# Expert tiles of a mixture-of-experts stage: gate and up products computed transposed, with weights loaded tile by tile

### What is the reference?

```python
def _swiglu(x, gu_w, dn_w):
    gate, up = jnp.split(x @ gu_w, 2, axis=-1)
    gate = jnp.clip(gate, -10.0, 10.0)
    return jax.nn.silu(gate) * up @ dn_w
...
for e in range(E):
    out = out + comb[:, e:e + 1] * _swiglu(xn, gate_up_w[e], down_w[e])
```

### What does the change do?

Gate and up are computed with a 128 by 128 block of the tile's weights as the stationary operand and the transposed tokens as the moving one: eight matmuls of 128 columns in place of two of 512. The result has hidden units on partitions, so it is the stationary operand of the down product as it is; the four transpositions of `hid` on TensorE and their copy by ScalarE are left out. The gate and up weights are no longer loaded once (4,096 KB); the sync engine reads the tile's expert and loads 512 KB for each tile into a ring of four. On TensorE the down product of a tile comes in the third step after its token transposition, not the fourth. The order of VectorE's `step_m` is as it was.

```diff
@@ sync engine
+            def load_weights(t, u):
+                e = sp.value_load(expert_of[0:1, bass.ds(t, 1)], min_val=0, max_val=E - 1)
+                if not known(t) or t >= RING:
+                    sp.wait_ge(s_gu_ps, 2 * (t - RING) + 2)
+                sp.dma_start(gate_up[:, u, :], inp["gate_up"][:, bass.ds(e, 1), :].rearrange("p a f -> p (a f)")).then_inc(s_wt[u], 16)
...
                     load_tile(i, u)
+                    load_weights(i, u)
@@ ScalarE
-            def tile_hT(t, u):
-                act.wait_ge(s_hidT_ps, t + 1)
-                wait_past(act, s_y_ps, t - 1)
-                act.copy(hidT[:, u % 2, :, :], ps_nat[:, u % 2, :].rearrange("p (c t) -> p c t", c=4)).then_inc(s_hidT, 1)
@@ TensorE
-            def tile_gate_up(t, u, e):
+            def tile_gate_up(t, u):
                 pe.wait_ge(s_xgT, t + 1)
+                pe.wait_ge(s_wt[u], 4 * (t - u) + 16)
                 wait_past(pe, s_hid, t - 1)
                 for half in range(2):
-                    pe.matmul(ps_tr[:, 2 * (u % 2) + half, :], xgT[:, u, :],
-                              gate_up[:, bass.ds(e, 1), half * F:(half + 1) * F].rearrange("p a f -> p (a f)"),
-                              start=True, stop=True).then_inc(s_gu_ps, 1)
-
-            def tile_hid_transpose(t, u):
+                    for c in range(4):
+                        mm = pe.matmul(ps_tr[:, 2 * (u % 2) + half, c * P:(c + 1) * P],
+                                       gate_up[:, u, half * F + c * P:half * F + (c + 1) * P], xgT[:, u, :], start=True, stop=True)
+                    mm.then_inc(s_gu_ps, 1)
+
+            def tile_down(t, u, e):
                 pe.wait_ge(s_hid, t + 1)
-                wait_past(pe, s_hidT, t - 1)
-                for c in range(4):
-                    mm = pe.transpose(ps_nat[:, u % 2, c * P:(c + 1) * P], hid[:, u % 2, c * P:(c + 1) * P], ident[:])
-                mm.then_inc(s_hidT_ps, 1)
-
-            def tile_down(t, u, e):
-                pe.wait_ge(s_hidT, t + 1)
                 wait_past(pe, s_y, t)
                 for c in range(4):
-                    mm = pe.matmul(ps_out[:, 0, 0:128], hidT[:, u % 2, c, :],
+                    mm = pe.matmul(ps_out[:, 0, 0:128], hid[:, u % 2, c * P:(c + 1) * P],
                                    down[:, bass.ds(e, 1), c, :].rearrange("p a d -> p (a d)"), start=(c == 0), stop=(c == 3))
                 mm.then_inc(s_y_ps, 1)
...
             def step_m(i, u):
-                gate_up_now, down_now = not known(i) or 1 <= i <= TILES_RUN, not known(i) or 4 <= i <= TILES_RUN + 3
-                if gate_up_now:
-                    tile_gate_up(i - 1, (u - 1) % RING, coming[0] if u else expert(i - 1))
-
+                down_now = not known(i) or 3 <= i <= TILES_RUN + 2
                 if down_now:
-                    e_down = expert(i - 4)
-                coming[0] = expert(i) if u < RING - 1 and (not known(i) or i < TILES_RUN) else None
+                    e_down = expert(i - 3)
+                if not known(i) or 1 <= i <= TILES_RUN:
+                    tile_gate_up(i - 1, (u - 1) % RING)
                 if not known(i) or i < TILES_RUN:
                     tile_transpose(i, u)
-                if not known(i) or 3 <= i <= TILES_RUN + 2:
-                    tile_hid_transpose(i - 3, (u - 3) % RING)
                 if down_now:
-                    tile_down(i - 4, u, e_down)
+                    tile_down(i - 3, (u - 3) % RING, e_down)
@@ VectorE, tile_hidden
-                wait_past(dve, s_hidT_ps, t - 1)
+                wait_past(dve, s_y_ps, t - 1)
```

More of the change, by code:

```diff
@@ L170, in xattn_ffn_kernel @@
         hid = q_space[:, 2 * F:4 * F].rearrange("p (r f) -> p r f", r=2)
-        hidT = k_space[:, 0:8 * P].rearrange("p (r c t) -> p r c t", r=2, c=4)
         y_tile = sb("y_tile", [P, RING, P])
@@ L262, in xattn_ffn_kernel @@
         s_hid = sem("s_hid")
-        s_hidT_ps = sem("s_hidT_ps")
-        s_hidT = sem("s_hidT")
         s_y_ps = sem("s_y_ps")
@@ L267, in xattn_ffn_kernel @@
         s_xg = [sem(f"s_xg{u}") for u in range(RING)]
+        s_wt = [sem(f"s_wt{u}") for u in range(RING)]
         s_yst = [sem(f"s_yst{u}") for u in range(RING)]
@@ L336, in _ @@
                               (sh_down, "sh_down"), (before, "before"), (tile_no, "tile_no"),
-                              (first_rank, "first_rank"), (gate_up, "gate_up"), (down, "down")):
+                              (first_rank, "first_rank"), (down, "down")):
                 sp.dma_start(dst[:], inp[name]).then_inc(s_moe_in, 16)
@@ L569, in _ @@
             pipelined(act, step_a, B, 5)
-            act.wait_ge(s_moe_in, 16 * 10)
+            act.wait_ge(s_moe_in, 16 * 9)
             def copy_zT(b, u):
@@ L618, in step_m @@
                     tile_xT(i, u)
-                if not known(i) or 3 <= i <= TILES_RUN + 2:
-                    tile_hT(i - 3, (u - 3) % RING)
                 if not known(i) or 1 <= i <= TILES_RUN:
@@ L803, in _ @@
             pe.wait_ge(s_o, 6 * B)
-            pe.wait_ge(s_moe_in, 16 * 10)
+            pe.wait_ge(s_moe_in, 16 * 9)
             def transpose_z(b, u):
@@ L895, in tile_down @@
+                    mm.then_inc(s_gu_ps, 1)
+            def tile_down(t, u, e):
+                pe.wait_ge(s_hid, t + 1)
                 wait_past(pe, s_y, t)
                 for c in range(4):
-                    mm = pe.matmul(ps_out[:, 0, 0:128], hidT[:, u % 2, c, :],
+                    mm = pe.matmul(ps_out[:, 0, 0:128], hid[:, u % 2, c * P:(c + 1) * P],
                                    down[:, bass.ds(e, 1), c, :].rearrange("p a d -> p (a d)"), start=(c == 0), stop=(c == 3))
                 mm.then_inc(s_y_ps, 1)
-            coming = [None]
@@ L920, in _ @@
             pe.wait_ge(s_hid, TILES_RUN)
-            pe.wait_ge(s_hidT, TILES_RUN)
             pe.wait_ge(s_y, TILES_RUN)
@@ L1157, in _ @@
             link(dve.tensor_tensor(rstd[:], rstd[:], once[:], ALU.mult))
-            dve.wait_ge(s_moe_in, 16 * 10)
+            dve.wait_ge(s_moe_in, 16 * 9)
             def normalise_z(b, u):
```

### What does the profiler show before the change?

How to read it: one execution, slowest core, us unless ns; L and a number is a source line. 1 busy time by engine, 2 the same in 40 slices (tenths; PEclk the granted TensorE clock), 3 DMA queues, 4 the chain that set the end, 5 groups by cost and what they waited for, 6 DMA issues and landing times.

```text
span 1174.3 us, 23898 instructions
## 1 busy us (share of the span) xinstructions
PE 911.1 (78%) x6951; PEld 628.1 (53%) x6952; DVE 813.7 (69%) x1749; ACT 500.4 (43%) x1363; POOL 427.7 (36%) x434
## 2 busy tenths in 40 slices
PE   3999999986363199999997277777777777847776
PEld 2777777755232066666665145555545555535555
DVE  4899999987636054544453268878788787579996
ACT  3777777753110044444443133323333332226553
POOL 2211111102177500000001677666576343255554
PEclk9999999995585599999999579989999999869997
DMA  3000000560011111111111110000000000000000
GB/s 116 10 11 9 9 9 9 226 191 1 5 51 49 52 30 42 40 42 42 40 42 44 34 34 18 20 17 18 18 18 18 4 7 0 1 1 14 18 20 20
DMA packets 51198, 39.74 MB, mean 34 GB/s; under 512 B 7037, under 2 KB 47997, under 8 KB 50901
## 3 DMA queue, kind: packets, MB, share of 16 engines
q1 hardware_dynamic: 47061, 30.85, 8.4%
q0 software_dynamic: 4096, 8.40, 2.3%
HBM read 23.49 MB, written 15.73 MB: 33 GB/s over the span
## 4 chain that ended last, share of the span: by engine, by line
PE 50%; DVE 26%; issue 11%; POOL 7%; ACT 4%; DMA 1%; DVEq 1%; ACTq 0%; POOLq 0%
PE ps_tr L882 11%; PE ps_out L897 6%; PE ps_tr L748 6%; POOL sorted_x L438 5%; PE ps_tr L957 5%; DVE head_max L1379 5%; PE ps_nat L759 4%; PE ps_nat L983 3%; PE ps_out L769 3%; PE ps_tr L752 3%; PE ps_nat L890 3%; DVE shift_hi L1387 2%; DVE shift_lo L1389 2%; ACT gate_up L657 2%; DVE head_sum L1375 2%
## 5 line engine op out<-in xcount | busy, mean ns | idle before, releaser
L554 ACT ACTIVATE probs<-ps_tr,neg_max 128x128 f32<-128x128 f32 x512 | 139.8, 389 | 57.7 <-DVE neg_max L1127 43.7
L476 POOL TENSOR_TENSOR gate_up<-gate_up,head_sum 128x1280 f32<-128x1280 f32 x32 | 94.1, 2942 | 137.2 <-DVE head_sum L1375 137.2
L882 PE MATMUL ps_tr<-gate_up,xgT 128*128 x288 | 137.6, 601 | 2.1 <-ACT xgT L604 2.1
L448 POOL DMA_INDIRECT zn<-sorted_y,row x32 | 32.0, 999 | 245.8 <-DMA sorted_y<-y_tile 240.3
L657 ACT ACTIVATE gate_up<-ps_tr 128x1024 f32<-128x1024 f32 x64 | 65.5, 1024 | 121.1 <-PE ps_tr L957 121.1
L957 PE MATMUL ps_tr<-shift_hi,identb 128*128 128x512 bf16 x128 | 44.9, 437 | 76.9 <-DVE shift_lo L1389 76.9
L401 POOL TENSOR_TENSOR slotted<-kT,slot_mask 128x512 f32<-128x512 f32 x32 | 33.4, 1044 | 195.2 <-ACT kT L541 195.2
L1307 DVE COPY y_tile<-ps_out 128x128 f32<-128x128 f32 x72 | 21.0, 292 | 113.5 <-PE ps_out L897 113.5
L1127 DVE TENSOR_REDUCE neg_max<-ps_tr 128x4 f32<-128x512 f32 x128 | 82.1, 681 | 18.4 <-PE ps_tr L752 18.2
L604 ACT ACTIVATE xgT<-ps_in,beta,gamma 128x128 f32<-128x128 f32 x72 | 33.0, 458 | 144.9 <-PE ps_in L873 144.9
L1133 DVE COPY probs<-ps_nat 128x512 f32<-128x512 f32 x128 | 82.1, 682 | 4.8 <-PE ps_out L769 3.4
(11 more groups left out here) (215 smaller groups left out, 2084.5 us busy)
## 6 DMA issues: line engine op xcount, KB each, us to landing
sorted_x<-zeros SPq DMA_DIRECT2D x1, 4608.0 KB, 31.9
xg<-sorted_x SPq DMA_DIRECT2D x72, 64.0 KB, 1.8
sorted_y<-y_tile SPq DMA_DIRECT2D x72, 64.0 KB, 1.6
ctxT<-ctxT_dram SPq DMA_DIRECT2D x64, 64.0 KB, 1.8
gate_up<-gate_up_dram SPq DMA_DIRECT2D x1, 4096.0 KB
x_res<-x_dram SPq DMA_DIRECT2D x4, 512.0 KB, 5.8
down<-down_dram SPq DMA_DIRECT2D x1, 2048.0 KB
out_dram<-down SPq DMA_DIRECT2D x32, 64.0 KB, 1.5
```

The source lines that it names most:

```text
L476: pool.tensor_tensor(part, part, head_sum[:, u % 2:u % 2 + 1, BY_VECTOR:].broadcast_to([P, H, P - BY_VECTOR]), ALU.mult).then_inc(s1_norm_ ...
L554: ins = act.activation(probs_nat[:, s, j, :], ps_tr[:, s, j * P:(j + 1) * P], ACT.Exp, bias=neg_max[:, u % 2, 4 * s + j:4 * s + j + 1])
L882: pe.matmul(ps_tr[:, 2 * (u % 2) + half, :], xgT[:, u, :], gate_up[:, bass.ds(e, 1), half * F:(half + 1) * F].rearrange("p a f -> p (a f)" ...
```

### What were the times without the change?

| quantity | value |
|---|---|
| time, median of 3 runs | 1172.1 us (1170.73 to 1172.38) |
| profiled execution, its own time | 1176.31 us |
| profiled execution, span | 1174.3 us |
| PE (TensorE) busy | 911.1 us, 78% of the span |
| DVE (VectorE) busy | 813.7 us, 69% |
| ACT (ScalarE) busy | 500.4 us, 43% |
| PE busy in 450 to 630 us (inside the expert tiles) | 180.00 of 180.00 us |
| DVE busy in the same stretch | 88.38 us |
| ACT busy in the same stretch | 83.42 us |
| DMA share and rate in the same stretch | 0.14, 41 GB/s |
| granted TensorE clock in the same stretch | 1.00 |

### Did it help?

The kernel now needs 4.0% more time.

The changed kernel takes 1218.57 us (median of 4 runs, 1213.41 to 1221.25), the kernel before 1171.45 us in the same comparison (4 runs, 1170.73 to 1172.38): a ratio of 1.0396, interval 1.0361 to 1.0432, so 47 us slower. The profiled execution of the changed kernel took 1213.41 us, its span is 1211.6 us.

A forecast was written before the change was run, and what follows sets the result against it. TensorE alone bounded the expert tiles; its 0.38 us saving would go to a loop of 0.89+0.17+0.13+0.68+0.29+0.15+0.89 = 3.20 us a step against 3.16, 3 us more over 72 tiles. Start about 1 later, tail about 2 shorter: 1174 us, range 1156 to 1190.

The forecast's parts named there:

- TensorE's own work falls from 3.16 to 2.78 us a step: Expert tiles: transpositions' 0.44 us drops, gate and up take 1.78 instead of 1.72; 27 us less over 72 tiles.
- A new loop through clip and copy takes the gain away: Each expert-tile step: down product waits for copy, copy for clip, clip for first gate half; 3.20 us against 3.16.
- the forecast terms before the down product: In the loop: first half 0.89, drain 0.17, wake 0.13, clip 0.68, copy 0.29, TensorE's wake and first weight load 0.15 us.
- The down product then takes 0.89 us until the next gate matmul: Last term of the step's loop on TensorE: the down product at 0.89 us, as in the kernel before.
- register loads as a danger: Slow side in the expert tiles: register loads or late weights could add 0.2 us to a step, about 14 us.
- The weights loaded for each tile don't bind: Expert-tile transfers: 640 KB in 3.2 us are 200 GB/s, one large load moved 352; nearly two steps to land.
- 1 was forecast: Start of the expert tiles: the first weights delay it by about 1 us.
- Removing the one large load of all experts' weights gains nothing: Beside the former large load: no gain from its removal, as TensorE was busy 9.97 of 10 us there.
- The way to the other side, about 1146 us: Expert tiles: copy doesn't hold the down product, TensorE keeps 2.78 us a step; about 1146 us; chance of faster 0.29.

### Why was the prediction wrong?

The main cause of the measured outcome: the down product of a tile was moved one step earlier on TensorE, while VectorE's copy that frees the one result buffer stayed where it was, behind a clip that waits for the gate product of the same step. So the down product waits for that copy in each step. That wait stops TensorE's sequencer once in each step, so a register load placed right behind the down product lies open as well. With the copy alone moved one step earlier the kernel took 1150.34 us instead of 1218.57, where the kernel before took 1171.19. With the register load alone moved behind the gate and up matmuls it took 1178.91 us. So 40 of the 47 us are the register load behind the wait, and about 8 are what the loop through clip and copy costs beyond the gain of the left-out transpositions.

**TensorE's own work falls from 3.16 to 2.78 us a step.** Right in mechanism and nearly in size. Without the wait, four steps took 11.45 us, 2.86 each. Of four gate and up products two took 1.80 us, one 1.87 and one 1.98, where 1.78 was forecast for each.

**A new loop through clip and copy takes the gain away.** The forecast was that in each step the down product waits for the copy, the copy for the clip, and the clip for the first half of the gate product. Right for this first part: the forecast terms before the down product sum to 2.31 us, and the trace has 2.32 on average from the first gate matmul to the first down matmul. The close match is in part luck, as two errors inside it nearly cancel: from the end of the copy to the down product it was 0.25 us, not 0.15, and the copy started 0.61 us after the clip's start, not 0.68.

**The down product then takes 0.89 us until the next gate matmul.** This is the step that failed. The 0.89 was taken from a chain without gaps, in which instructions stood queued ahead, and applied to a place right behind a wait of the sequencer, with a register load in it. There the sequencer hands out the four down matmuls (0.4 us from the first register operation to the last), loads the next expert number (0.30 us, 0.7 from its first operation to the check behind it) and then meets the waits of the gate product, all after the wait is over: 1.49 us on average over four steps, 0.60 more than forecast, and 72 times 0.60 is 43 us. The sum was forecast at 1174 us; with this term it is 1217, and 1218.57 were measured. In the profiles the stage grew by 44.4 us. The prediction did name register loads as a danger, but sized them with late weights at 0.2 us a step, for which it gave no row, and its range ended at 1190 us. With the register load moved behind the gate and up matmuls, and the wait left in place, the kernel took 1178.91 us at 3.22 us a step, where the prediction had 3.20 for the loop. Its two parts were then 2.23 and 0.99 us, not 2.31 and 0.89, so here too the sum is closer than its parts. The kernel before made two register loads for each tile, and TensorE was busy 180.00 of 180 us beside them; it is the place behind the wait that makes the load costly.

The Trainium skill, page "TensorE: Matmul & The Clock Gate", section "Architectural detail: the array is 16× 32×32, not 1× 128×128", says that TensorE has a queue 64 deep which can also pull weight loads ahead of matmuls under way. The traces agree that work is handed out ahead: with the copy one step earlier, so without the wait, the register load was done at 479.7 us, about 1.25 us before the gate matmul behind it started. The depth itself no run here shows.

**The weights loaded for each tile don't bind.** Right. Each 512 KB landed in 3.5 us, beside 172 GB/s of traffic in all. With the loads left out after the fourth tile (most tiles then use another expert's weights) the kernel took 1220.1 us, no less than with them. With the copy one step earlier the transfers ran at 228 GB/s in all, beside a TensorE that was busy 130.00 of 130 us. At the start the first gate matmul came at 407.49 us instead of 405.85, 1.6 us later (1 was forecast).

**Removing the one large load of all experts' weights gains nothing.** Right within 0.5 us: the scatter of the rows, the last thing ahead of the expert tiles, ends at 402.9 us before (400.67 + 2.26) and at 402.4 after (400.15 + 2.26). With the copy one step earlier, where the large load is gone as well, it ends at 403.0 us.

**The way to the other side, about 1146 us.** This was the case in which the copy does not hold the down product. The change as made doesn't bring it, so this way did not come about. The copy moved one step earlier brings it, and gave 1150.34 us; the price was close, with 2.86 us a step where it had 2.78.

### What carries over to other kernels?

When an operation is moved to an earlier step of a software pipeline, move the operation that frees its buffer with it, or look up in the other engine's order what stands ahead of that operation. A time read from a chain without gaps was too short behind a wait (0.89 us became 1.49 here). Behind a wait, count also what the sequencer has to do before the next matmul, register loads first of all. Put register loads behind a long batch of queued work, not right behind a short product that waited.

### What did the runs show of the hardware that was not expected?

- A register load on TensorE's queue lasts 0.30 us, but together with its address, its check and the waits behind it the next weight load starts about 1.0 us after it (480.8 to 481.77). Placed behind the down product that waits it cost 40 us in 72 tiles (1218.57 against 1178.91 us); placed there without the wait it cost 0.8 us or nothing (1150.34 against 1149.56 us).
- One step in four is longer, the one at the end of a turn of the loop: behind the wait the gap there is 0.58 us, in the other three steps 0.22, 0.31 and 0.23 us. Without the wait one gate and up product in four took 1.98 us, the others 1.80 to 1.87. What takes the time is not shown.
- The second attention, which the change doesn't touch, was longest in the profile of the kernel before: 342.0 us from its first to its last maximum over heads, against 337.3 in the changed kernel, 339.6 with the register load moved, 337.0 with the copy one step earlier, 338.4 with both, 337.7 with weights loaded for four tiles only. TensorE's busy time in this stretch differs by as much: 263.58 us before, 262.02 in the next longest and 258.26 in the shortest, for 2428 to 2430 records, while VectorE's stayed between 270.80 and 271.59. The granted clock was 0.94 in the two longest and 0.95 in the others. As the profiled execution before took 1176.31 us against a median of 1171.45, this looks like a difference between executions and not an effect of the change; that is not shown, and why the clock differs stays open.
